# Linear attention and a quantised feed-forward layer: VectorE's order in the first phase, and the place of the weight transposes in SyncE's queue

**Profile.** One profiled execution on the slowest core, in us unless ns is written; L12 is line 12 of the kernel. 1 busy time (PEld: TensorE's weight loads), 2 busy tenths in 40 slices (PEclk: granted clock), 3 DMA queues, 4 the chain that ended last, 5 costly groups with the idle time before them and its releaser, 6 DMA issues.

```text
span 648.0 us, 10952 instructions; the slowest of 8 cores (639.5 to 648.0 us)
## 1 busy us (share of the span) xinstructions
PE 605.3 (93%) x3520; PEld 334.7 (52%) x3520; DVE 389.5 (60%) x585; ACT 368.6 (57%) x687; POOL 161.1 (25%) x89
## 2 busy tenths in 40 slices
PE   2779999899999999988899999999999999999866
PEld 1334544344444444555556565656565656565522
DVE  4240637547756775473666666666666667676793
ACT  2464013333334333388877777777777777777640
POOL 2100000000000000051444444444444444444340
PEclk9889999899999999999999999999999999999998
DMA  8993519977688646223223353343434343433233
GB/s 179 241 194 84 102 30 144 181 163 179 147 186 194 180 108 156 56 66 131 57 91 117 128 116 129 114 132 111 135 106 138 105 140 102 143 99 113 66 106 106
DMA packets 87945, 82.26 MB, mean 127 GB/s; under 512 B 72656, under 2 KB 72656, under 8 KB 87504
## 3 DMA queue, kind: packets, MB, share of 16 engines
q1 hardware_dynamic: 85008, 69.48, 39.0%
q0 software_dynamic: 2880, 12.06, 10.9%
HBM read 55.57 MB, written 16.78 MB: 112 GB/s over the span
## 4 chain that ended last, share of the span: by engine, by line
PE 84%; DMA 6%; DVE 3%; ACT 2%; issue 2%; ACTq 1%; DVEq 1%; POOL 0%; SPq 0%; POOLq 0%
PE att L365 16%; PE att L303 16%; PE ffp L378 16%; PE mm L327 16%; PE mm L303 15%; DMA lnT<-ln_tm 3%; DMA xr<-x 2%; PE kvp L339 2%; PE ffp L312 2%; DVE y L516 1%; DVE tr L510 1%; ACTq L630 1%; DVEq L511 1%; PE kvp L312 1%; DVE xr L592 1%
## 5 line engine op out<-in xcount | busy, mean ns | idle before, releaser
L378 PE MATMUL ffp<-wd_sb,ln_tm 128*128 128x512 bf16 x512 | 118.7, 386 | 6.7 <-DMA ln_tm<-xdb 5.2
L757 POOL TENSOR_TENSOR xr<-xr,kt 128x1024 f32<-128x1024 f32 x32 | 75.3, 2356 | 197.9 <-DVE wv_sb L572 189.9
L365 PE MATMUL att<-wk_sb,wv_sb 128*128 128x512 bf16 x512 | 120.9, 379 | 3.7 <-DVE wv_sb L572 3.4
L327 PE MATMUL mm<-lnT,wq_sb 128*128 128x256 bf16 x1024 | 117.2, 273 | 0.0
L303 PE MATMUL mm<-wk_sb,lnT 128*128 128x512 bf16 x448 | 106.7, 393 | 5.0 <-DMA lnT<-ln_tm 2.8
L327 PEld LDWEIGHTS mm<-lnT,wq_sb 128*128 128x128 bf16 x1024 | 100.1, 98 | 17.6
L585 DVE SCALAR_TENSOR_TENSOR xr<-att,xr 128x1024 f32<-128x1024 f32 x32 | 39.2, 1225 | 104.7 <-PE att L365 104.6
L303 PE MATMUL att<-wv_sb,lnT 128*128 128x512 bf16 x448 | 101.5, 379 | 0.0
L753 POOL TENSOR_TENSOR xr<-xr,kt 128x1024 f32<-128x1024 f32 x32 | 75.7, 2371 | 76.8 <-DMA kt<-bffn 76.8
L378 PEld LDWEIGHTS ffp<-wd_sb,ln_tm 128*128 128x128 bf16 x512 | 50.5, 99 | 64.2 <-issue 12.4
L502 DVE CAST vt<-att 128x512 bf16<-128x512 f32 x56 | 38.6, 690 | 74.1 <-PE att L303 74.1
(11 more groups left out here) (81 smaller groups left out, 583.0 us busy)
## 6 DMA issues: line engine op xcount, KB each, us to landing
xr<-x SPq DMA_DIRECT2D x57, 512.0 KB, 4.1
out<-xr SPq DMA_DIRECT2D x32, 512.0 KB, 2.9
l<-wf SPq DMA_DIRECT2D x8, 512.0 KB, 6.3
xr<-x POOLq DMA_DIRECT2D x7, 512.0 KB, 12.5
wv_sb<-wv POOLq DMA_DIRECT2D x2, 1024.0 KB, 17.8
wq_sb<-wq POOLq DMA_DIRECT2D x4, 512.0 KB, 9.3
xr<-wp POOLq DMA_DIRECT2D x4, 512.0 KB, 7.4
wk_sb<-wk POOLq DMA_DIRECT2D x2, 512.0 KB, 12.2
```

The lines of the kernel that those rows point to most:

```text
L327: m = e.matmul(mm[i % 2][:, 256 * j:256 * (j + 1)], w_cols(wq, c, 128 * (2 * p + j), 128), lnT[:, c * NTOK + st * 256:c * NTOK + (st + 1) ...
L365: m = e.matmul(mm[2 + g], qs(4 * st + c // 2)[:, o:o + 128], w_half(wk, c, g), start=(c == 0), stop=(c == 7))
L378: m = e.matmul(kvp[g], xdT(n)[:, 128 * c:128 * (c + 1)], w_cols(wd, c, 512 * g), start=(c == 0), stop=(c == 7))
L757: e.tensor_tensor(xs2(n), xs2(n), bf_bc, ALU.add).then_inc(xf, 1)
```

**Starting point.**

- time, median of 3 runs: 647.4 us (647.15 to 649.37)
- the profiled execution's own time: 649.53 us
- its span on core 6, the slowest: 648.0 us
- spans of cores 0 to 7: 641.8, 645.9, 641.9, 645.5, 645.1, 639.5, 648.0, 641.2 us
- granted TensorE clock, cores 0 to 7: 0.988, 0.989, 0.992, 0.990, 0.989, 0.994, 0.984, 0.993
- busy: PE, DVE, ACT, POOL: 93%, 60%, 57%, 25%
- TensorE busy in 60 to 120, 120 to 180, 180 to 240 us: 59.70, 57.47, 60.00 us of 60
- transposes of normalised tiles (L244), issue to landing: 3.0 / 4.6 / 10.2 us (least, median, most)
- transposes of weight slices (L236), issue to landing: 2.7 / 3.1 / 6.9 us

**Task.**

```python
# x: (8, 4096, 1024) float32; one entry of the batch on each core
def attn(x):                       # 16 heads of 64
    q, k, v = split(x @ W_qkv.T)
    q, k = exp(-0.5 * q**2), exp(-0.5 * k**2)
    kv = einsum('bhnd,bhne->bhde', k, v)
    z = 1.0 / (einsum('bhnd,bhd->bhn', q, k.sum(axis=2)) + 1e-06)
    out = einsum('bhnd,bhde,bhn->bhne', q, kv, z)
    return out @ W_proj.T + b_proj
def ffn(x):                        # both operands rounded to an fp6 grid,
    xd, wd = mx_dequant(x), mx_dequant(weight)   # one scale per block of 32
    return xd @ wd.T + bias
x = x + attn(layernorm(x))
x = x + ffn(layernorm(x))
```

**Patch.** In the tile loop of the first phase VectorE now normalises tile n + 2 and takes the statistics of tile n + 3 ahead of both evictions of V(n), instead of between and behind them. In SyncE's queue the transpose of weight slice j moves from tile 10 + 3j to tile 11 + 3j, that is, behind the transpose of that tile; the last one stands behind the loop.

```diff
@@ sync_program
-            j, r = divmod(n - 10, 3)
-            if r == 0 and 0 <= j < 8:
+            j, r = divmod(n - 11, 3)
+            if r == 0 and 0 <= j < 7:
                 wd_transpose(j)
+        wd_transpose(7)
         e.wait_ge(kvm, NT)
@@ vector_program
         for n in range(HEAD, NT):
-            v_evict(0, n)
             if n + 2 < NT:
                 norm1(n + 2)
-            v_evict(1, n)
             if n + 3 < NT:
                 stats1(n + 3)
+            v_evict(0, n)
+            v_evict(1, n)
             j = wf_slot(n)
```

**Forecast.** The prediction took TensorE to set the first phase's pace; removing 4.3 us of waits and slow matmuls gave 643.7 us for the slowest core, but other cores limit the gain to about 2 us off 647.4: 645.4 us, range 643.0 to 648.0.

**Outcome.** Change in run time: +0.86%.

| | before | after |
|---|---|---|
| time, median of 11 runs each | 649.37 us | 653.87 us |
| ratio, 95% interval | | 1.0086 [1.0059, 1.0114] |
| profiled execution: own time / span of the slowest core | 649.53 / 648.0 us | 651.14 / 649.6 us |
| mean span of the eight cores, profiled execution | 643.6 us | 646.6 us |
| mean span of a core, all runs of the comparison | 642.5 us | 646.3 us |

The interval leaves out the runs in which one die was disturbed; so do the two rows on mean spans. For before these two rows are from 15 runs made beside the experiments.

A forecast was written before the change was run, and what follows sets the result against it.

The forecast's parts named there:

- TensorE sets the pace, and the change saves only where it waits for a transposed tile: First phase, slowest core: two waits for transposed normalised tiles, 0.30 and 2.54 us, plus 1.49 us of slower matmuls, 4.3 us together.
- the normalisation comes about 3 us sooner, more than the 2.54 us missing: Late tile on the slowest core: normalising ahead of a V eviction gains about 3 us, covering TensorE's 2.54 us wait.
- the tile's transpose no longer stands behind the weight's: SyncE's queue after a quantised weight tile: lead hardly grows on VectorE, but the tile's transpose gets ahead; no separate size given.
- 0.7 us are left, so the later evictions don't hold up TensorE: After a quantisation, the second V eviction ends at 156.84 us, its accumulation starts at 157.54 us, so TensorE shouldn't wait.
- The way to slower that the prediction named: Evictions after the eight quantisations miss the 0.7 us by 0.5 us each: TensorE waits 4 us, 651 us in all.
- the time is that of the slowest core, so about 2 us off: Other cores ended at 645.1 to 645.9 us and not all have the long landing, so the median falls about 2 us.

**Why the prediction was wrong.**

**The main cause.** The change made TensorE wait longer for the DMA transposes of normalised tiles, because it sends transfers to SyncE's queue in bursts, in two ways, and each alone is enough. Each such wait, in all six profiled kernels, was for a tile whose transpose had a load of GpSimd's queue beside it. VectorE's new order alone measured a ratio of 1.0136 [1.0083, 1.019], the weight transposes a tile later alone 1.0081 [1.0045, 1.0117], the two together 1.0086 [1.0059, 1.0114]. With the early normalisations kept, but the quantisation moved ahead of the V evictions and the weight transposes put back, the ratio was 0.997 [0.994, 0.9999]. The costs don't add up; the intervals of the order alone and of both together overlap, so whether the queue's edit softens that of the order is open. The mean core, over the runs, lost 4.3 us by the order alone (three runs), 2.5 us by the queue alone and 3.9 us by both.

**What each half does.** In the old order a normalisation waits for the V product of its own turn of the loop, which comes every 7.4 us, and the quantisation, 4.5 us, nearly fits in VectorE's idle time: around the first one the normalisations start at 96.87, 105.00 and 111.63 us. In the new order a normalisation follows the V evictions of the turn before, and the quantisation stands between the two. It delays one tile, the V products of the next turn are done meanwhile, and so the next follows 3.45 us behind the first (92.10, 101.49 and 104.94 us); 40 of 168 successive transposes were issued under 5 us apart, none before. The second tile behind a quantisation landed in 8.7 us on average instead of 4.9. The other half takes the weight's transpose out of the pause ahead of the tile's transfers, where it landed in 3.5 us, and puts it behind three of them, where it lands in 6.8 us (alone) or 7.5 us (with the new order), and the next tile's transpose queues behind it.

**The load beside the burst.** GpSimd's queue loads eight pieces of the Q and projection weights in this phase, each released by the normalisation of one of the tiles 10, 12, ..., 24, whose own transpose is released by the same event. In the six profiled kernels all 116 transposes of tiles that took over 9 us to land had such a load in flight, and so had the tile behind each of the 62 waits of TensorE; the 421 transposes without a load beside them landed within 8.0 us. The burst lengthens landings by itself too: the second tile behind a quantisation landed in 7.2 us on average without a load beside it, against 3.1 us before, and with one in 9.3 us against 5.6 us. In the change the burst without a load never made a tile land after more than 7.8 us, and no tile that landed within 8.8 us made TensorE wait. This is read from the traces; no run leaves the loads out.

**Step "TensorE sets the pace, and the change saves only where it waits for a transposed tile": right.** Those waits are also where the time was lost: with the slower matmuls behind them 1.3 us per core before and 4.3 us after, a difference of 3.0 us, beside 2.2 us by which the first phase ended later.

**Step "the normalisation comes about 3 us sooner, more than the 2.54 us missing": wrong, and this is the step that failed.** The lead did grow. On core 6 the late tile's normalisation started 8.8 us before TensorE was ready for it, and 13.6 us after the change. But the time from its start until the tile had landed and TensorE could be released went from 11.1 to 17.5 us: 4.8 us gained, 6.4 us lost. The prediction took the landing as fixed at 10.20 us, where it depends on what else is in flight; the transpose landed after 15.39 us. The prediction itself said that the first tile behind a quantisation gains hardly any lead and the late tile about 3 us; it didn't draw from this that the two come closer by as much (6.63 us apart before, 3.45 us after).

**Step "the tile's transpose no longer stands behind the weight's": true of one tile only.** It holds for the first tile behind the quantisation. The prediction didn't ask for which tile the weight's transpose then stands in the way: the next one. On core 6 the issue of that tile's transpose took 7.89 us by itself, against 1.24 us before.

**Step "0.7 us are left, so the later evictions don't hold up TensorE": right in its outcome, with more left than it said.** No core shows TensorE waiting for a V eviction in that phase after the change; 1.65 us or more were left between an eviction and the accumulation that needs it, 2.0 us before. With the quantisation moved ahead of the evictions, they came up to 2.3 us later still, and TensorE lost 0.31 us, once in a core. The way to slower that the prediction named was thus not the one that came.

**Step "the time is that of the slowest core, so about 2 us off": the discount was sound, its sign turned.** The long landings strike now one core, now another. So the mean core lost 3.9 us over the runs (642.5 to 646.3 us) and the slowest 5.5 us (646.7 to 652.1 us), and a small range around three runs of before, 647.15 to 649.37 us, was too narrow: further runs put the median of before at 649.37 us, so that even an unchanged kernel would have come out above the forecast's upper end of 648.0 us.

**How the transfers stand to each other.** On SyncE's queue no transfer landed before the one issued ahead of it, in any of the 464 successive pairs that the change's eight cores issued from 88 to 265 us, so a transpose that is issued behind others can't pass them. In the Trainium skill the page "DMA: Bandwidth & Descriptors", section "Queues, rings and completion order", says that descriptors are consumed in ring order on each DMA engine; the order of landings in the trace agrees. Transfers on the other queue stretch too: the landings behind the longest waits (15.4 us in the change, 17.7 us in the new order alone, 14.6 us in the queue alone) all had a load of GpSimd's queue in flight that took 14.1 to 16.3 us itself, where such loads took 7.8 us on average in the kernel before. The Trainium skill, same page, section "Issuing engines are not separate DMA queues", says that transfers from the scalar, sync and gpsimd engines run on the same 16 DMA engines and interleave; the traces agree.

**What stays open.** How many of the microseconds of the worst landings belong to the load of GpSimd's queue, and whether moving those loads alone would remove the slowdown, wasn't tried. Nor is it shown why the queue alone costs the slowest core nearly as much as both halves (5.2 and 5.5 us), though its tile transposes land in 4.7 us on average, almost as before: in the profiled execution only 3 landed after over 9 us, and one of them made the slowest core.

**What to carry to other kernels.**

An operation taken off a steady trigger (here the V product) and made early also loses its even spacing. List what its end releases, on every queue, and look at the gaps in the issuing queue, above all behind the longest piece of work ahead of it; a landing time read from a trace holds only for the transfers that were in flight then. Move a long side job (here the quantisation) to where it doesn't push two such releases together, and leave its own transfer in the pause of the queue. If a lateness strikes a different core each time, the slowest core pays more than the mean.

**What was not expected of the hardware.**

- Issuing a transpose took SyncE 1.24 us on average with at most one other transfer in flight (148 issues of the kernel before), and up to 7.89 us with four in flight in the change, where none of 49 such issues took under 1.7 us; the load of x behind it was then issued 6.65 us later than otherwise (115.00 us).
- A transpose of one 128x1024 tile landed after 3.0 us at best; one in a burst after 15.4 us. With SyncE's queue alone changed, the traffic of core 0 fell for microseconds beside its late transpose: over 104 to 126 us it moved 148 GB/s on average, but only 16 to 71 GB/s in the six slices from the 18th on, 3.3 us, though the DMA engines were 90% busy or more in three of them (40 slices, start to end):

```profile
DMA  5939105994999939990593999949990109999439
GB/s 188 272 35 112 8 7 122 335 343 149 365 387 355 179 41 271 235 71 16 27 69 17 41 106 125 85 37 76 167 101 16 32 19 269 372 197 157 148 144 230
```

- After a wait of 3.2 to 4.2 us TensorE ran its next sixteen matmuls in 5.04 to 6.48 us instead of 3.61, in four of the five cases; in the fifth, after 3.33 us, it ran them in 3.61 us. Over 120 to 150 us the granted clock on core 6 was 0.89 of full speed after the change, 0.94 before, and 1.00 in the stretches on either side. The stretch's columns are its ends, its length, the busy time of each engine, the clock, the DMA share and GB/s:

```profile
120.00:150.00 30.00, 27.20 (x131) 12.68 (x134) 15.53 (x26) 9.12 (x19) 1.05 (x2) 0.89 0.95 192
```
